# A gated recurrence: bias as a product, gelu pieces moved, other filler products, and VectorE's order by chunk

### Which function is being tuned?

```python
def adapter_mlp(x, cond):            # B 32, T 256, D 256, rank 8
    c = layernorm(cond) * gamma + beta
    a1, b1, a2, b2 = split(gelu(c @ W1 + bias1) @ W2 + bias2)   # each [B, D, 8]
    u = einsum('btd,bdr->btr', x, a2)
    mid = gelu(x @ base_down + einsum('btr,blr->btl', u, b2))
    v = einsum('blr,btl->btr', b1, mid)
    return x + mid @ base_up.T + einsum('bkr,btr->btk', a1, v)

def step(h, z_t):                    # W = [Wh | Wz], leak = 1 - alpha
    gate = sigmoid(h @ Wh.T + z_t @ Wz.T + b)
    h = tanh(h * leak + gate * z_t)
    return h, h

z = x + adapter_mlp(x, cond)
out = z + scan(step, cond, z over t)
```

### What does the change do?

The gate's bias is no longer an operand of ScalarE's tanh. It becomes a product, once for each block and chunk, of the bias in three bfloat16 parts (rows 0, 32 and 64 of b_part) with a matrix of ones; b is loaded, split and scaled in the setup. In later blocks the gate bank of chunk 1 now starts with that product. One of the two gelu_hi pieces of chunk 1 goes from after the state tanh to before it in step 15, the other from step 0 of the next block to after the state tanh of step 15. The fillers of the last two blocks are three products of 512 columns in place of four transposes, and in block 14 they stand in four steps alone. VectorE takes rest and leak of chunk 0, and then those of chunk 1, where it took both rests first. Three hid_lo pieces of block 1 move into the setup, ahead of the first z pieces, and some products of steps 1 and 2 change places.

```diff
+            def gate_bias(n, m, start):
+                if start:
+                    wait(pe, gate_out, 2 * TB * (n - 1))
+                pe.matmul(pre_gate[n % 2][m][:, :], b_part[:, m * P:(m + 1) * P], ones_bf[:, :],
+                          start=start, stop=False, skip_group_check=True)
...
-                first = part == "hh" and k == 1
+                first = part == "hh" and k == 1 and m == 0
                 if first:
-                    wait(pe, gate_out, 2 * TB * (n - 1))
+                    pe.wait_ge(v_masked, 2 * (n + 1))
...
             def keep_busy():
-                for _ in range(4):
-                    pe.transpose(mlp[1][:, 0:P], ident[:, :], ident[:, :])
+                for _ in range(3):
+                    product(mlp[1][:, :], up_hi, hid_hi[:, 0, :], 0, 0, start=True, stop=True)
...
                 if mid and s == 1:
                     up_base(n + 1, 1, 0, ("lh", "hl"))
-                    up_base(n + 1, 1, 1, ("hh", "lh"))
+                    up_base(n + 1, 1, 1, ("hh",))
+                    gate_bias(n + 1, 1, True)
                 if mid and s == 2:
-                    up_base(n + 1, 1, 1, ("hl",))
+                    up_base(n + 1, 1, 1, ("lh", "hl"))
                     up_base(n + 1, 0, 0, ("hh", "lh"))
...
                     gate_z(n + 1, 1, 1, "lh")
+                    gate_bias(n + 1, 0, False)
...
-                if n == LAST or (not front and s > 8):
+                if n == LAST or (not front and s in (8, 9, 11, 14)):
                     keep_busy()
...
+            pe.wait_ge(s_bias, 1)
+            for m in range(C):
+                gate_bias(0, m, True)
...
-                                   ACT.Tanh, bias=half_b[:, c:c + 1], scale=gate_scale).then_inc(gate_out, 1)
+                                   ACT.Tanh, scale=gate_scale).then_inc(gate_out, 1)
...
             def early_side_work(s, n):
-                if mid and n > 0 and s == 0:
-                    gelu_hi(n + 1, 1, 1)
                 if front and s == 14:
                     gelu_hi(n + 2, 0, 1)
+                if front and s == 15:
+                    gelu_hi(n + 2, 1, 0)
...
                 if front and s == 15:
-                    gelu_hi(n + 2, 1, 0)
+                    gelu_hi(n + 2, 1, 1)
...
-            def rest_of_h(n, s):
+            def rest_of_h(n, s, c):
                 t = TB * n + s
-                for c in range(C):
-                    dve.wait_ge(h_made if c == 0 else hi_made, 2 * t + c + 1)
-                    dve.tensor_tensor(h_lo[:, c, :], h_all[:, n % 2, c, s, :], h_hi[:, c, :],
-                                      ALU.subtract).then_inc(lo_made, 1)
+                dve.wait_ge(h_made if c == 0 else hi_made, 2 * t + c + 1)
+                dve.tensor_tensor(h_lo[:, c, :], h_all[:, n % 2, c, s, :], h_hi[:, c, :],
+                                  ALU.subtract).then_inc(lo_made, 1)
...
-                if mid and s in (0, 1):
+                if mid and s in (0, 1) and (n > 0 or (1, s) not in FIRST_LO):
                     hid_lo_piece(n + 1, 1, s)
...
+            for m, half in FIRST_LO:
+                hid_lo_piece(1, m, half)
             for m in (1, 0):
                 z_piece(0, m, 0)
...
                     if n < LAST or s < TB - 1:
-                        rest_of_h(n, s)
-                        leak(n, s)
+                        for c in range(C):
+                            rest_of_h(n, s, c)
+                            leak(n, s, c)
```

More of the change, by code:

```diff
@@ L25, with build @@
 VARIANCE = 6
-def build(nc, x, cond, small, Wt, up, down_in, w1_in, W2, out):
+def build(nc, x, cond, small, Wt, up, down_in, w1_in, W2, b, out):
     B, D = cond.shape
@@ L72, in build @@
         wz_hi, wz_lo = (sb(f"wz_{w}", [P, C, D], F32R) for w in ("hi", "lo"))
+        ones_bf = sb("ones_bf", [P, TOK], BF16)
+        b_rows, b_rest = (sb(f"b_{w}", [P, D]) for w in ("rows", "rest"))
+        b_hi, b_mid, b_part = (sb(f"b_{w}", [P, D], BF16) for w in ("hi", "mid", "part"))
         w1 = sb("w1", [P, C, D])
@@ L94, in build @@
         stat = sb("stat", [B, 8])
[L95 to L98, removed]
+        small_sb = sb("small_sb", [P, 4 * C + C * B + 4 * C * R])
+        cols = small_sb[:, 0:4 * C].rearrange("p (i c) -> p i c", c=C)
+        condT = small_sb[:, 4 * C:4 * C + C * B].rearrange("p (c b) -> p c b", c=C)
+        biasT = small_sb[:, 4 * C + C * B:].rearrange("p (q c r) -> p q c r", q=4, c=C)
         leak_col = sb("leak_col", [P, C])
-        half_b = sb("half_b", [P, C])
         cT = sb("cT", [P, C, B])
@@ L117, in build @@
         h_lo = sb("h_lo", [P, C, B], F16)
-        s_cond_in, s_small, s_w, s_up, s_down, s_w1 = (sem(n) for n in (
-            "cond_landed", "small_landed", "w_landed", "up_landed", "down_landed", "w1_landed"))
+        s_cond_in, s_small, s_b, s_w, s_up, s_down, s_w1 = (sem(n) for n in (
+            "cond_landed", "small_landed", "b_landed", "w_landed", "up_landed", "down_landed", "w1_landed"))
         s_w2 = [[sem(f"w2_landed{i}{k}") for k in range(C)] for i in range(4)]
-        s_parts = sem("weight_parts_ready")
+        s_zero, s_parts, s_bias = sem("zeroed"), sem("weight_parts_ready"), sem("bias_parts_ready")
         s_scaled = sem("weight_scaled")
@@ L160, in build @@
         QS = (2, 3, 1, 0)
+        FIRST_LO = ((0, 0), (0, 1), (1, 0))
         TAIL = ((0, SH), (SH, TB - 3), (TB - 3, TB))
@@ L554, in _ @@
                     pe.matmul(pre_gate[0][m][:, 0:B], wT[:, k, m * P:(m + 1) * P], condT[:, k, :],
-                              start=(k == 0), stop=False, skip_group_check=True)
+                              start=False, stop=False, skip_group_check=True)
             pe.wait_ge(s_rows, 2)
@@ L637, in side_work @@
                 if front and s == 15:
-                    gelu_hi(n + 2, 1, 0)
+                    gelu_hi(n + 2, 1, 1)
+            act.wait_ge(s_zero, 1)
+            for i in range(3):
+                nc.scalar.dma_start(b_rows[32 * i:32 * i + 1, :],
+                                    b.rearrange("(a d) -> a d", a=1)).then_inc(s_b, 16)
             act.wait_ge(s_dve, VARIANCE)
@@ L743, in scan, with leak @@
                                            0.0, ALU.mult, ALU.add).then_inc(pre_made, 1)
-            def rest_of_h(n, s):
+            def rest_of_h(n, s, c):
                 t = TB * n + s
-                for c in range(C):
-                    dve.wait_ge(h_made if c == 0 else hi_made, 2 * t + c + 1)
-                    dve.tensor_tensor(h_lo[:, c, :], h_all[:, n % 2, c, s, :], h_hi[:, c, :],
-                                      ALU.subtract).then_inc(lo_made, 1)
-            def leak(n, s):
-                if s == TB - 1:
+                dve.wait_ge(h_made if c == 0 else hi_made, 2 * t + c + 1)
+                dve.tensor_tensor(h_lo[:, c, :], h_all[:, n % 2, c, s, :], h_hi[:, c, :],
+                                  ALU.subtract).then_inc(lo_made, 1)
+            def leak(n, s, c):
+                if s == TB - 1 and c == 0:
                     dve.wait_ge(z_made, 4 * (n + 2))
-                for c in range(C):
-                    leak_h(c, h_all[:, n % 2, c, s, :], *((n, s + 1) if s < TB - 1 else (n + 1, 0)))
+                leak_h(c, h_all[:, n % 2, c, s, :], *((n, s + 1) if s < TB - 1 else (n + 1, 0)))
             def side_work(s, n):
                 front, mid = n + 2 < NBLK, n + 1 < NBLK
-                if mid and s in (0, 1):
+                if mid and s in (0, 1) and (n > 0 or (1, s) not in FIRST_LO):
                     hid_lo_piece(n + 1, 1, s)
@@ L787, in link @@
                 dve.wait_ge(s_dve, chain[0])
+            dve.memset(b_rows[:, :], 0.0).then_inc(s_zero, 1)
             dve.wait_ge(s_cond_in, 16)
@@ L807, in _ @@
             link(dve.tensor_scalar(leak_col[:, :], cols[:, 3, :], -2.0, 2.0, ALU.mult, ALU.add))
-            link(dve.tensor_scalar(half_b[:, :], cols[:, 4, :], 0.5, None, ALU.mult))
+            link(dve.memset(ones_bf[:, :], 1.0))
+            link(dve.memset(b_part[:, :], 0.0))
+            dve.wait_ge(s_b, 16 * 3)
+            link(dve.tensor_copy(b_hi[:, :], b_rows[:, :]))
+            link(dve.tensor_tensor(b_rest[:, :], b_rows[:, :], b_hi[:, :], ALU.subtract))
+            link(dve.tensor_copy(b_mid[:, :], b_rest[:, :]))
+            link(dve.tensor_copy(b_part[0:1, :], b_hi[0:1, :]))
+            link(dve.tensor_copy(b_part[32:33, :], b_mid[32:33, :]))
+            link(dve.tensor_tensor(b_part[64:65, :], b_rest[64:65, :], b_mid[64:65, :], ALU.subtract))
             def add_bias2(i, bnk):
@@ L843, in _ @@
                               w_unit_col[:, 0:1], None, ALU.mult).then_inc(s_scaled, 1)
+            dve.tensor_scalar(b_part[:, :], b_part[:, :], w_unit_col[:, 0:1], None, ALU.mult).then_inc(s_bias, 1)
             dve.wait_ge(mid_made, 2)
@@ L866, in _ @@
                 leak_h(c, condT[:, c, :], 0, 0)
-            for half in range(2):
-                hid_lo_piece(1, 0, half)
             for n in range(NBLK):
@@ L895 @@
```

(3 more changed lines are left out.)

### Where does the old version spend its time?

How to read it: one execution, slowest core, us unless ns; L and a number is a source line. 1 busy time by engine, 2 the same in 40 slices (tenths; PEclk the granted TensorE clock), 3 DMA queues, 4 the chain that set the end, 5 groups by cost and what they waited for, 6 DMA issues and landing times.

```text
span 442.6 us, 13551 instructions
## 1 busy us (share of the span) xinstructions
PE 426.5 (96%) x4808; PEld 301.3 (68%) x4808; DVE 360.1 (81%) x1824; ACT 298.1 (67%) x1736; POOL 27.9 (6%) x39
## 2 busy tenths in 40 slices
PE   6989999999999999999999999999999999998897
PEld 3447867676666767676766767676767767677685
DVE  3245888888888888888888888888888888887775
ACT  2033776767777777777777777767777777775644
POOL 2000000010101000010101010000101010000000
PEclk9999999999999999999999999999999999998955
DMA  7970236362524245362634244353635242240301
GB/s 269 423 292 9 88 96 97 97 97 97 83 55 108 47 106 87 97 97 97 97 86 75 57 105 67 97 96 97 97 97 91 61 97 44 63 84 1 48 1 50
DMA packets 11444, 42.66 MB, mean 96 GB/s; under 512 B 1488, under 2 KB 2160, under 8 KB 10352
## 3 DMA queue, kind: packets, MB, share of 16 engines
q0 software_dynamic: 4176, 15.21, 22.0%
q1 hardware_dynamic: 7200, 26.58, 17.5%
HBM read 18.19 MB, written 23.59 MB: 94 GB/s over the span
## 4 chain that ended last, share of the span: by engine, by line
DVE 55%; ACT 22%; PE 14%; DMA 4%; issue 3%; SPq 1%; DVEq 0%; ACTq 0%
DVE pre L740 24%; ACT pre L603 15%; DVE h_lo L749 9%; DVE pre L731 7%; ACT z_hi L589 5%; PE pre_gate L436 4%; DMA w<-in_W 4%; DVE z_lo L725 4%; DVE zp L703 4%; PE mlp L296 3%; DVE hid_lo L719 3%; PE mlp L364 2%; DVE u_sb L695 2%; DVE v_sb L695 2%; PE pre_gate L296 1%
## 5 line engine op out<-in xcount | busy, mean ns | idle before, releaser
L740 DVE TENSOR_TENSOR_SCAN pre<-zp,pre 128x64 f32<-128x64 f32 x512 | 121.4, 284 | 49.8 <-ACT pre L603 49.8
L603 ACT ACTIVATE pre<-pre_gate,half_b 128x32 f32<-128x32 f32 x512 | 112.5, 258 | 67.8 <-DVE pre L731 46.2
L436 PEld LDWEIGHTS pre_gate<-h_hi,wh_part 128*128 128x128 f16 x1530 | 73.9, 97 | 95.5 <-ACT h_hi L611 91.6
L436 PE MATMUL pre_gate<-h_hi,wh_part 128*128 128x32 f16 x1530 | 119.4, 179 | 3.8 <-ACT h_hi L611 3.4
L436 PE MATMUL pre_gate<-h_all,wT 128*128 128x32 f32 x510 | 106.5, 292 | 0.0
L731 DVE SCALAR_TENSOR_TENSOR pre<-h_all,leak_col,zp 128x32 f32<-128x32 f32 x510 | 105.9, 253 | 0.0
L749 DVE TENSOR_TENSOR h_lo<-h_all,h_hi 128x32 f16<-128x32 f32 x510 | 80.8, 185 | 2.7 <-ACT h_all L612 2.7
L436 PEld LDWEIGHTS pre_gate<-h_all,wT 128*128 128x128 f32 x510 | 78.3, 193 | 1.9
L611 ACT ACTIVATE h_hi<-pre 128x32 f16<-128x32 f32 x256 | 50.8, 198 | 42.3 <-DVE pre L740 42.3
L612 ACT ACTIVATE h_all<-pre 128x32 f32<-128x32 f32 x512 | 72.3, 195 | 0.0
L436 PE MATMUL pre_gate<-h_lo,wh_part 128*128 128x32 f16 x765 | 72.0, 178 | 0.0
(11 more groups left out here) (114 smaller groups left out, 469.1 us busy)
## 6 DMA issues: line engine op xcount, KB each, us to landing
xT<-in_x SPq DMA_DIRECT2D x16, 512.0 KB, 4.1
w<-in_W SPq DMA_DIRECT2D x8, 1024.0 KB, 15.7
out<-h_all POOLq DMA_DIRECT2D x15, 512.0 KB, 5.5
out<-z_hi SPq DMA_DIRECT2D x14, 512.0 KB, 4.9
out<-z_lo POOLq DMA_DIRECT2D x14, 512.0 KB, 5.3
wT<-in_Wt SPq DMA_DIRECT2D x1, 512.0 KB, 10.9
out<-yT SPq DMA_DIRECT2D x1, 512.0 KB, 2.7
down<-in_down SPq DMA_DIRECT2D x1, 256.0 KB, 2.8
```

What stands on the lines that cost most here:

```text
L436: return pe.matmul(pre_gate[n % 2][m][:, s * B:(s + 1) * B], weights[:, m * P:(m + 1) * P], h, start=False, stop=stop, skip_group_check=True)
L603: act.activation(gl[c][:, :, 0], pre_gate[n % 2][c][:, s * B:(s + 1) * B], ACT.Tanh, bias=half_b[:, c:c + 1], scale=gate_scale).then_inc(g ...
L740: dve.tensor_tensor_scan(pre[c].rearrange("p b j -> p (b j)"), zp[:, n % 2, c, s, :, :].rearrange("p b j -> p (b j)"), gl[c].rearrange("p ...
```

### How fast was the old version?

| what | value |
|---|---|
| time, median of 3 runs | 446.34 us (444.94 to 446.88) |
| profiled execution | 444.28 us, span 442.6 us |
| PE (TensorE matmul) busy | 426.5 us, 96% |
| PEld (weight load) busy | 301.3 us, 68% |
| DVE (VectorE) busy | 360.1 us, 81% |
| ACT (ScalarE) busy | 298.1 us, 67% |
| chain that ended last | DVE 55%, ACT 22%, PE 14%, DMA 4%, issue 3% |

### What was expected?

A recurrence of 256 steps through four engines, about 1.52 us each, was taken as the bound. 446.3 - 5 - 3 - 3 - 1.5 + 0.5 = 434.3 us; predicted 434, between 427 and 441.

### Faster or slower?

Change in run time: -2.8%.

The changed kernel takes 432.9 us (median of 4 runs, 432.24 to 434.81) against 445.97 us (median of 4), a ratio of 0.9715, 95% interval 0.9676 to 0.9754. The profiled spans are 430.7 and 442.6 us.

A forecast was written before the change was run, and what follows sets the result against it.

The forecast's parts named there:

- VectorE's order: In ordinary steps, chunk 0's leak no longer waits for the second h_lo piece: 0.11 us off the chain, 5 us gained.
- strongest counter-case: TensorE becomes the limit as chunk 1's rest arrives 0.17 us later: 14 us cost, about 453 us; chance of slower 0.05.
- ScalarE's steps (z_hi copies, gelu): z_hi copies in four of sixteen steps and gelu steps with almost no ScalarE slack cannot all keep the 0.11 us.
- Step 0: At a block's start, moving the late gelu piece removes TensorE's 0.24 us stall in about 13 blocks: 3 us.
- The end: Last block: real products hold TensorE's upper clock, 3 us; fewer block 14 fillers and shorter early-step chain, 1.5 us more.
- Bias products and setup: Two bias products a block fit beside side work; two more plus VectorE work in the setup cost about 0.5 us.

### Why the forecast of 434 us was close, though one step had the wrong sign

The main cause of the gain is that the gate's tanh no longer reads a per-partition bias. With zeros given back as that operand, and everything else as changed, the tanh took 261 ns instead of 182 and the kernel 448.9 us instead of 432.9: 16 us, more than the whole gain. In the traces the part behind the first gate grew by 14.7 us. The new order of VectorE took back about 11 us: with the old order alone restored the kernel took 422.0 us.

The gate of chunk 0 waits for two marks, VectorE's leak and TensorE's product with the rest of chunk 0. In the timeline of the kernel before the two come almost together:

```profile
206.44 0.41 DVE L731 SCALAR_TENSOR_TENSOR pre<-h_all,leak_col,zp 128x32 f32<-128x32 f32 x2
206.51 0.20 PE L436 MATMUL pre_gate<-h_lo,wh_part 128*128 128x32 f16 x2
206.73 0.44 ACT L603 ACTIVATE pre<-pre_gate,half_b 128x32 f32<-128x32 f32 x2 [0.43 <-DVE pre L731]
```

The first leak, 0.25 us long, ends at 206.69. The gate starts at 206.73, 0.22 us after the start of the product, and it starts 0.22 us after it in the changed kernel and with the old order restored too.

- **VectorE's order, forecast as 5 us gained: wrong in sign.** The argument was that the leak of chunk 0, moved ahead of the second rest of h, takes 0.11 us off the chain to the gate. That holds only if the leak alone is what the gate waits for. It was a near tie, and TensorE's product sets the same start without the leak. The early leak is of no use, and the rest of chunk 1 starts 0.26 us after that of chunk 0 in place of about 0.13. TensorE's last gate product waits for it, and in TensorE's fixed order the next side work stands behind that product. Many steps take 1.47 us with the new order and 1.43 to 1.44 with the old; over blocks 1 to 13 the means are 1.50 and 1.45 us.
- **The strongest counter-case, chunk 1's rest arriving late, was put at 14 us and given little weight: it happened.** The rest came about 0.13 us later, and that cost 9.9 us with a bias operand on the tanh and 10.9 us without. Its result, a slower kernel, was hidden by the shorter tanh. With operand and new order both present the kernel took 448.9 us, above the 445 us of before.
- **The bias operand was missing from the sum.** The forecast counted the bias products as a cost, and nothing for the tanh. The tanh stands in every one of 256 steps, and on the chain of the kernel before it has 0.27 us. In the old order the operand was worth 16.9 us, 0.066 us a step. The Trainium skill, "ScalarE: Activation LUTs", section "What ACT_TABLE_LOAD costs", says that each per-partition pointer operand adds about 93 ns to an activation; this trace agrees in kind, with 79 ns.
- **ScalarE's steps (z_hi copies, gelu) were said to keep the old pace: about so in the changed kernel, but nothing holds them there.** The four steps with z_hi copies still average 1.52 us and the six gelu steps 1.49. Yet the chains of these steps hold a gate tanh too: with the short tanh and the old order they take 1.43 to 1.47 us instead of 1.52.
- **Step 0, 3 us forecast: right in mechanism, too large in size.** The stall on the late gelu piece is gone. Putting that piece back in the changed kernel raised step 0 from 1.54 to 1.66 us, 1.4 us over thirteen blocks. With VectorE's old order and a bias operand, step 0 took 1.58 us against 1.75 before, 2.2 us over thirteen blocks.
- **The end, 3 and 1.5 us forecast: right in mechanism.** With transposes as fillers and the late gelu piece again, the granted clock over the last 26 us was 0.58, steps took 1.66 us instead of 1.44, and the last two blocks lost 3.9 us. One of four executions of that kernel kept a mean clock of 0.995 and took 433.9 us, the others 438.0 to 439.4. The traces of before and after differ there by 5.6 us, the shorter tanh included.
- **Bias products and setup, 0.5 us: about right, and not measured well.** The first gate came 0.44 us later in the changed kernel's trace, and 0.6 to 1.1 us later in three other traces with the same setup and a full clock there. Without the products of blocks 1 to 15 the kernel took 431.9 us, about 1 us less, with intervals that overlap. The hid_lo pieces in the setup and the exchanged products of steps 1 and 2 were not put back alone.

So a gain of 5 us that was a loss of 11, and a gain of 16 that was not in the sum, came to the 5 us of the forecast by luck, and left the total within about 1.4 us. The time was right and the account of it was not.

Why does removing a bias product of 0.23 us help so little, if the chain that ended last is 90% TensorE? The timeline suggests a loop over two steps: TensorE's h_lo product, the gate's tanh, the scans, a side piece of VectorE, rest, leak, rest, then TensorE's last gate product, its side work and the next gate products. Work taken out of one step only made the next wait longer (1.50 and 1.51 us became 1.43 and 1.60). In the last block, where VectorE mostly has no side piece ahead of the rests, the order made no difference: 21.63 us new, 21.61 us old. That fits the loop. It is read from the timelines; no run moved TensorE's wait by itself.

### What carries over to other kernels?

Before moving an operation earlier, name both marks that its consumer waits for; the mark that looks last may be a near tie, and what is pushed back may hold up an engine with a fixed order of work. On a recurrence, count what an operand costs in an instruction of every step: a per-partition bias of 79 ns was worth 16 us here. When several parts change at once, put each back alone even if the total came out as forecast.

### What did the runs show of the hardware?

- The tanh of 128 x 32 elements takes 182 ns without and 261 ns with a per-partition bias tile, whose values here were zero. A bias product of 512 columns took 0.23 us on TensorE's chain in the trace with VectorE's old order restored. Leaving thirty of them out, some 6.9 us of TensorE, shortened the kernel by about 1.0 us, with intervals that overlap.
- A chain that is 90% one engine did not mean that this engine's work was the limit. The same eleven gate products showed as 0.44 to 0.69 us at the full clock, waits included; only their growth from run to run gave the wait away.
- With four transposes a step as fillers the profiled execution had a granted clock of 0.58 over its last 26 us, and 0.50, the lower level of 1.2 GHz, from 415 us on. With three products of 512 columns it was 1.00 there. The two differ in kind and in size, and these runs do not separate that. Nor does it fall each time: one of four executions with the transposes had a mean clock of 0.995.
